# An eleventh one-hot table for the second half of the batch, dense columns loaded feature-major, and a new order of the last stages, in a recommendation tower

## What was changed

An eleventh table (of 1250 rows) is looked up by one-hot matmuls, but for tiles 2 and 3 alone, as a third `back`; for tiles 0 and 1 it is gathered as before. So tiles 2 and 3 have 15 gathers each, tiles 0 and 1 still 16, now in four groups. The ids of the eleventh table are spread, in half precision as the others, for 256 samples. The dense rows are handed over feature-major and loaded by two DMAs straight into both places in `cols`; their transposes and the two copies of them fall away. The order of steps changes: the groups of tile 2 that end its set stand behind `mlpd` and `mlp3`, two of tile 2's `mlpz` steps stand among the last groups of tile 3, and one fewer among tile 3's grams. Six matmuls instead of 14 stand ahead of the last `mlpz`.

```diff
-N_ONEHOT = 10
-SPLIT = N_ONEHOT - 2
+N_FULL = 10
+N_LATE = 1
+N_ONEHOT = N_FULL + N_LATE
+SPLIT = N_FULL - 2
 ONEHOT = sorted(range(len(ROWS)), key=lambda f: ROWS[f])[:N_ONEHOT]
-GATHERED = [f for f in range(len(ROWS)) if f not in ONEHOT]
-
-ORDER = [0] + [1 + f for f in ONEHOT + GATHERED]
-SIZES = (4, 4, 4, 3, 1)
-FROM = [sum(SIZES[:g]) for g in range(len(SIZES))]
-GROUPS = [GATHERED[a:a + k] for a, k in zip(FROM, SIZES)]
+GATHERED = ONEHOT[N_FULL:] + [f for f in range(len(ROWS)) if f not in ONEHOT]
+ORDER = [0] + [1 + f for f in ONEHOT[:N_FULL] + GATHERED]
+SIZES = [(4, 4, 4, 4), (4, 4, 4, 4), (4, 4, 4, 2, 1), (4, 4, 4, 2, 1)]
+
+
+def group(t, g):
+
+    a = (0 if t < TILES // 2 else N_LATE) + sum(SIZES[t][:g])
+    return range(a, a + SIZES[t][g])
+
+
 KMAX = max(ROWS[f] for f in ONEHOT) // TR
 KH = KMAX // 2
 WARM = 4
 WARM_ON = 3
-WARM_END = 14
+WARM_END = 6
...
-    onehot onehot dense onehot group onehot group onehot group onehot group group onehot onehot
+    onehot onehot onehot group onehot group onehot group onehot group onehot onehot
     group group front back group front
-    gram gram gram back gram gram group group gram back gram gram back
-    gram gram gram gram group mlpd gram gram gram gram group
-    mlpz mlpz group mlpz mlpz mlp2 mlp2 mlp2 mlp2 group group mlpd mlp3
+    gram gram gram back gram gram group gram back gram back gram
+    gram gram gram gram group mlpd gram back gram gram back gram group
+    mlpz mlpz mlpz mlpz mlp2 mlp2 mlp2 mlp2 group mlpd mlp3 group group
     gram gram gram mlpz gram gram mlpz gram mlpz gram gram mlpz group mlp2 mlp2 mlp2 mlp2 mlp3 mlpd group
-    group mlpz group group
-    gram gram gram mlpz gram gram mlpz gram gram mlpz gram
+    mlpz group mlpz group group
+    gram gram gram mlpz gram gram mlpz gram gram gram
     mlp2 mlp2 mlp2 mlp2 mlp3 mlpd
...
-        dense_sb = sb("dense_sb", [P, TILES, D])
...
+        def samples(j):
+
+            return BACK if j >= N_FULL else slice(0, TILES * P)
+
+        def reuse(engine, j):
+
+            if j >= N_FULL:
+                engine.wait_ge(s_back, j - 2 - SPLIT + 1)
+            elif j >= 2:
+                engine.wait_ge(s_ohused, 2 * (j - 1))
...
-            sp.dma_start(dense_sb[:], dense.rearrange("(p t) d -> p t d", t=TILES)).then_inc(s_dense, 16)
+            for c in (0, NF):
+                sp.dma_start(cols[:, c, 0:TILES * P], dense).then_inc(s_dense, 16)
...
-                for n, f in enumerate(GATHERED):
-                    nc.gpsimd.indirect_dma_start(
-                        emb[:, t, n, :], None, tables[f],
-                        bass.IndirectOffsetOnAxis(ap=ids_sb[:, t, f:f + 1], axis=0),
-                    ).then_inc(s_gather[t][max(g for g, a in enumerate(FROM) if a <= n)], 16)
+                for g in range(len(SIZES[t])):
+                    for n in group(t, g):
+                        f = GATHERED[n]
+                        nc.gpsimd.indirect_dma_start(
+                            emb[:, t, n, :], None, tables[f],
+                            bass.IndirectOffsetOnAxis(ap=ids_sb[:, t, f:f + 1], axis=0),
+                        ).then_inc(s_gather[t][g], 16)
...
-                nc.tensor.matmul(id_ps[j % 2][0:TR, :], pick_sb[:, j, :], ids_f16[:], start=True, stop=True
+                nc.tensor.matmul(id_ps[j % 2][0:TR, samples(j)], pick_sb[:, j, :], ids_f16[:, samples(j)], start=True, stop=True
...
-                if s[0] == "dense":
-                    claim()
-                    pe.wait_ge(s_const, 16)
-                    pe.wait_ge(s_dense, 16)
-                    for t in range(TILES):
-                        last = nc.tensor.transpose(bank_of(n)[:, t * P:(t + 1) * P], dense_sb[:, t, :], ident)
-                    last.then_inc(s_full, 1)
-                    n += 1
-                elif s[0] == "onehot":
+                if s[0] == "onehot":
...
+                    if s[1] + 2 < N_ONEHOT:
+                        spread_ids(s[1] + 2)
...
+                            pe.wait_ge(s_dense, 32)
...
-                if s[0] in ("onehot", "front") and s[1] + 1 < N_ONEHOT:
+                if s[0] in ("onehot", "front") and s[1] + 1 < N_FULL:
...
-                        if moves[n][0] == "dense":
-                            nc.scalar.activation(cols[:, NF, 0:TILES * P], column_in(n), ACT.Copy)
                         nc.scalar.activation(column_out(n), column_in(n), ACT.Copy).then_inc(s_act, 1)
+                    if s[0] == "back" and s[2] == 1 and N_FULL <= s[1] + 2 < N_ONEHOT:
+                        ids_down(s[1] + 2)
+                        part_hi(s[1] + 2)
+                        share(s[1] + 2)
...
+                elif s[0] == "back" and s[2] == 1 and N_FULL <= s[1] + 2 < N_ONEHOT:
+                    prepare(s[1] + 2)
...
-        given("dense", inputs["r_dense_features"]),
+        given("dense", np.asarray(inputs["r_dense_features"]).reshape(P, TILES, D).transpose(2, 1, 0).reshape(D, TILES * P)),
```

More of the change, by code:

```diff
@@ L91, in build @@
     ALU, ACT = mybir.AluOpType, mybir.ActivationFunctionType
+    every_group = [(t, g) for t in range(TILES) for g in range(len(SIZES[t]))]
     counts = {}
@@ L98, in build @@
         n = counts[kind] = counts.get(kind, -1) + 1
-        of = {"dense": (), "group": divmod(n, len(GROUPS)), "gram": divmod(n, SUBS), "front": (SPLIT + n,),
+        of = {"group": every_group[n] if kind == "group" else (), "gram": divmod(n, SUBS), "front": (SPLIT + n,),
               "back": (SPLIT + n // 2, n % 2), "mlpz": divmod(n, N1), "mlp2": divmod(n, 4)}
@@ L103, in build @@
     moves = [s[:2] if s[0] == "back" else s for s in steps
-             if s[0] in ("dense", "onehot", "front", "group") or s[0] == "back" and s[2] == 0]
+             if s[0] in ("onehot", "front", "group") or s[0] == "back" and s[2] == 0]
     def moved(s):
@@ L110, in before @@
     def before(s):
-        return [moved(x) for x in steps[:steps.index(s)] if x[0] in ("dense", "onehot", "front", "group", "back")]
+        return [moved(x) for x in steps[:steps.index(s)] if x[0] in ("onehot", "front", "group", "back")]
     evictions = [moved(s) for s in steps if s in moves or s[0] == "back" and s[2] == 1]
@@ L161, in build @@
         s_ids, s_const, s_dense, s_w1, s_w2 = map(sem, ("s_ids", "s_const", "s_dense", "s_w1", "s_w2"))
-        s_gather = [[sem(f"s_gather{t}_{g}") for g in range(len(GROUPS))] for t in range(TILES)]
+        s_gather = [[sem(f"s_gather{t}_{g}") for g in range(len(SIZES[t]))] for t in range(TILES)]
         s_table = [sem(f"s_table{i}") for i in range(TB)]
@@ L203, in complete @@
         def complete(t):
-            return [m for m, s in enumerate(moves) if s[0] in ("dense", "onehot", "front")
+            return [m for m, s in enumerate(moves) if s[0] in ("onehot", "front")
                     or s[0] == "back" and t >= TILES // 2 or s[0] == "group" and s[1] == t]
@@ L213, in filled @@
                 return (s_front if moves[n][0] == "front" else s_back), moves[n][1] - SPLIT + 1
-            return s_full, len([m for m in moves[:n + 1] if m[0] in ("dense", "group")])
+            return s_full, len([m for m in moves[:n + 1] if m[0] == "group"])
         def ktiles(j):
             return ROWS[ONEHOT[j]] // TR
+        def samples(j):
[5 more added lines that the diff above has]
+                engine.wait_ge(s_ohused, 2 * (j - 1))
         def half_rows(j, half):
@@ L237, in column_out @@
             if s[0] == "group":
-                at = 1 + N_ONEHOT + FROM[s[2]]
-                return cols[:, at:at + len(GROUPS[s[2]]), s[1] * P:(s[1] + 1) * P]
+                at = 1 + N_FULL + group(*s[1:]).start
+                return cols[:, at:at + SIZES[s[1]][s[2]], s[1] * P:(s[1] + 1) * P]
             if s[0] in ("front", "back"):
                 return cols[:, 1 + s[1], FRONT] if s[0] == "front" else cols[:, 1 + s[1], BACK]
-            return cols[:, 0 if s[0] == "dense" else 1 + s[1], 0:TILES * P]
+            return cols[:, 1 + s[1], 0:TILES * P]
         def column_in(n):
@@ L246, in column_in @@
             if s[0] == "group":
-                k = len(GROUPS[s[2]])
+                k = SIZES[s[1]][s[2]]
                 return bank_of(n)[:, 0:k * P].rearrange("d (f p) -> d f p", p=P)
@@ L393, in _ @@
                     claim()
[L394 to L397, removed]
+                    if (t, g) == (0, 0):
+                        pe.wait_ge(s_const, 16)
+                    pe.wait_ge(s_gather[t][g], 16 * SIZES[t][g])
+                    for i, f in enumerate(group(t, g)):
+                        last = nc.tensor.transpose(bank_of(n)[:, i * P:(i + 1) * P], emb[:, t, f, :], ident)
                     last.then_inc(s_full, 1)
@@ L403, in _ @@
                     if sub == 0:
+                        if t == 0:
+                            pe.wait_ge(s_dense, 32)
                         for by in (s_act, s_dve):
@@ L492, in ids_down @@
                         act.wait_ge(s_dist, 2 * (j - TB))
```

(21 more changed lines are left out.)

## The computation

```python
# ids: (512, 26); nine tables have 1000 rows, seven 1250, nine 12500, one 125000; all rows are 128 x f32
e = jnp.stack([tbl_f[ids[:, f]] for f in range(26)], axis=1)
combined = jnp.concatenate([dense[:, None, :], e], axis=1)          # (512, 27, 128)
z = jnp.einsum('bfd,bgd->bfg', combined, combined)[:, iu, ju]       # (512, 351)
h = jnp.concatenate([z, dense], axis=1)
h = jnp.maximum(h @ W_top1 + b_top1, 0.0)                           # 479 -> 512
h = jnp.maximum(h @ W_top2 + b_top2, 0.0)                           # 512 -> 256
y = h @ W_top3                                                      # 256 -> 1
```

## Where the time went without the edit

| | |
|---|---|
| time, three runs | 114.35 us (114.02 to 114.51) |
| profiled execution | 113.84 us, span 112.0 us |
| TensorE matmul busy | 104.5 us (93%) |
| VectorE, ScalarE busy | 52.0 us (46%), 52.6 us (47%) |
| GpSimd busy (64 gathers) | 65.3 us (58%), the last gather issued at 86.4 us |
| TensorE 0 to 80 us / 80 to 95 / 95 to 112 | 78.5 / 13.5 / 14.3 us busy |
| granted clock of TensorE, 80 to 95 us | 0.89 (1.00 in every other stretch) |
| chain that ended last | TensorE 70%, ScalarE 11%, DMA 9% |

### Profiler output for the unedited kernel

How to read it: one execution, slowest core, us unless ns; L and a number is a source line. 1 busy time by engine, 2 the same in 40 slices (tenths; PEclk the granted TensorE clock), 3 DMA queues, 4 the chain that set the end, 5 groups by cost and what they waited for, 6 DMA issues and landing times.

```text
span 112.0 us, 3577 instructions
## 1 busy us (share of the span) xinstructions
PE 104.5 (93%) x1531; PEld 85.0 (76%) x1531; DVE 52.0 (46%) x125; ACT 52.6 (47%) x85; POOL 65.3 (58%) x68
## 2 busy tenths in 40 slices
PE   4899999999999999989999799999998599999990
PEld 1276767668777687978899699997997498884980
DVE  5799693988989969950211220202041002320020
ACT  3537999999999999950301214300032401010110
POOL 0777777777777777777777777777777100000000
PEclk9999999999999999999999999999999958999999
DMA  3889997387899993122243543322353100132000
GB/s 60 258 239 236 246 227 224 79 233 165 212 286 218 271 225 102 47 56 57 69 122 97 130 102 89 81 60 67 92 126 82 47 6 6 41 76 40 0 0 1
DMA packets 10773, 13.37 MB, mean 119 GB/s; under 512 B 6291, under 2 KB 7955, under 8 KB 10758
## 3 DMA queue, kind: packets, MB, share of 16 engines
q1 hardware_dynamic: 8544, 8.85, 31.0%
q0 software_dynamic: 2048, 4.20, 15.0%
q10 hardware_dynamic: 166, 0.11, 0.6%
HBM read 12.22 MB, written 0.92 MB: 117 GB/s over the span
## 4 chain that ended last, share of the span: by engine, by line
PE 70%; ACT 11%; DMA 9%; issue 3%; SPq 2%; DVE 2%; ACTq 0%; DVEq 0%
PE gram L417 16%; PE ring L339 16%; PE h_ps L445 11%; PE h_ps L339 8%; PE h_ps L464 5%; DMA table<-tbl 5%; ACT distance L504 3%; PE ring L396 3%; PE h_ps L396 3%; PE ring L440 3%; PE h_ps L433 3%; ACT table_hi L518 3%; ACT cols L543 2%; DMA z_dram<-z 2%; DMA zt<-z_dram 2%
## 5 line engine op out<-in xcount | busy, mean ns | idle before, releaser
L309 POOL DMA_INDIRECT emb<-tbl,ids_sb x64 | 65.1, 1018 | 21.8 <-issue 19.2
L593 DVE TENSOR_SCALAR onehot<-ids_near 125x512 fp32r<-125x512 f32 x64 | 23.9, 431 | 5.1 <-ACT ids_near L493 5.1
L339 PE MATMUL ring<-onehot,table_hi 125*128 125x512 f32 (+1 forms) x64 | 19.6, 396 | 0.1
L417 PE MATMUL gram<-cols 128*27 128x28 f32 x1024 | 18.4, 237 | 1.0 <-ACT cols L543 0.8
L417 PEld LDWEIGHTS gram<-cols 128*27 128x27 f32 x1024 | 16.3, 146 | 3.1 <-ACT cols L543 1.2
L339 PE MATMUL ring<-onehot,table_lo 125*128 125x512 f32 (+1 forms) x64 | 17.8, 368 | 0.0
L620 DVE COPY z<-gram 128x224 f32<-128x224 f32 x8 | 3.1, 392 | 30.4 <-PE gram L417 30.4
L543 ACT ACTIVATE cols<-ring 128x512 f32<-128x512 f32 (+3 forms) x19 | 9.2, 500 | 15.9 <-PE ring L396 13.0
L445 PE MATMUL h_ps<-zt,w1z_sb 126*128 126x128 f32 (+1 forms) x96 | 14.0, 293 | 0.5 <-DMA zt<-z_dram 0.5
L339 PEld LDWEIGHTS ring<-onehot,table_hi 125*128 125x128 f32 x64 | 11.6, 196 | 3.3 <-ACT onehot L510 0.8
L580 DVE TENSOR_TENSOR table_lo<-table,table_hi 125x512 fp32r<-125x512 f32 (+1 forms) x20 | 13.9, 694 | 0.0
(11 more groups left out here) (42 smaller groups left out, 83.0 us busy)
## 6 DMA issues: line engine op xcount, KB each, us to landing
table<-tbl SPq DMA_DIRECT2D x8, 448.0 KB
emb<-tbl,ids_sb POOLq DMA_INDIRECT x64, 5.1
z_dram<-z SPq DMA_DIRECT2D x8, 112.0 KB, 1.9
w1z_sb<-w1z SPq DMA_DIRECT2D x1, 756.0 KB
zt<-z_dram SPq DMA_DIRECT2D x8, 94.5 KB
table<-tbl SPq DMA_DIRECT2D x1, 560.0 KB
w_sb<-w SPq DMA_DIRECT2D x1, 512.0 KB
table<-tbl SPq DMA_DIRECT2D x2, 224.0 KB
```

Of the source, the lines that this page charges most:

```text
L309: nc.gpsimd.indirect_dma_start(emb[:, t, n, :], None, tables[f], bass.IndirectOffsetOnAxis(ap=ids_sb[:, t, f:f + 1], axis=0),).then_inc(s_ ...
L339: last = nc.tensor.matmul(o, part[:, j % 2, row, :], onehot[:, (2 * j + half) % OHB, row - rows[0], some_ids], start=(row == 0 and part is ...
L417: last = nc.tensor.matmul(gram[half][32 * q:32 * q + NF, NC * g:NC * (g + 1)], cols[:, 0:NF, at], cols[:, :, at], start=True, stop=True, t ...
L593: last = nc.vector.tensor_scalar(onehot[:, h % OHB, c, :], ids_near[:, j % TB, :], float(row), None, ALU.is_equal)
```

## Measured

Run time went up by 0.58%.

The changed kernel took 114.89 us in the median of 20 runs (114.01 to 117.61), the kernel before 114.02 us (113.16 to 114.51, 20 runs). The ratio is 1.0058, with a 95% interval of 1.0032 to 1.0085: 0.7 us slower. Seven of the changed kernel's 20 executions, and none of the kernel before, took over 1.5% more than the fastest of their kernel; all ratios here leave such executions out, and by the medians of all 20 the difference is 0.9 us.

What follows compares the result with a forecast made beforehand. ScalarE was taken as the chain up to 22 us, TensorE as the bound from there to tile 2's last gram at 81 us. The terms +1.4 + 0.8 - 0.9 - 1.6 = -0.3 us gave 114.0 us, between 112.3 and 115.4.

Steps and rivals of the forecast that it cites:

- the table: TensorE, 22 to 81 us: two half passes of 1.4 us and id spreading, +3.0 us; two transposes fewer, about 0.3 us.
- the shorter filling: At the end: last reading lands at 102.4 us, six fillers end near then instead of mlpz starting at 104.1: -1.6 us.
- The new order: Last stages: uncovered copies +0.6 us, tile 3's gram 0.8 us farther off, one mlpz less in its gram stage -0.9 us.
- the dense copies: Up to 22 us: ScalarE is the chain and two copies of 0.6 and 0.5 us lie on it: -1.1 us.
- The first mlpd: Before tile 2's grams end: it waits for an older bank, not the copy of the group just ahead: -0.8 us.
- the uncovered copies: Ahead of tile 2's gram: the groups put right there leave their copies uncovered: +0.6 us.
- the late preparation: Way to the slower side: late preparation of the eleventh table holds up the backs, 115.4 us; slower had chance 0.25.
- The trip of tile 2: After tile 2's grams: about 6 us through DRAM; deferred group and second mlpz put tile 3's gram about 0.8 us farther.
- One mlpz less: Tile 3's gram stage: it has one mlpz less, -0.9 us.
- a fall of the clock: Near 91 us: the clock's fall was expected to stay; no size given.
- the prediction's other way: Larger pauses before tile 3's gram and last mlpz make the clock fall longer: 115.4 us; slower had chance 0.25.
- Two gathers fewer: GpSimd, up to tile 2's grams: not on the chain, so two gathers fewer are worth nothing by themselves.

Runs made afterwards that it cites:

- the shifted program: Changed kernel with its three 512-column filling matmuls at the start replaced by 88 of 28 columns, later TensorE instructions 170 places farther on: 115.61 us, median of 4 runs.

## Looking back

### Why the prediction was wrong

It forecast 114.0 us, 0.3 us less than the kernel before; measured was 0.7 us more, still inside its range.

**The main cause.** The eleventh one-hot table costs more than the rest of the change gives back. Without its one-hot matmuls, everything else of the change kept, the kernel takes 0.9904 of the time before instead of 1.0058: the table costs 1.8 us, give or take 0.6. Of the rest only the shorter filling is shown to earn something, 0.8 us alone on the kernel before (0.9927). The new order of the last stages costs time as well, how much is open (below).

**The steps that failed.** The table was charged with 2.7 us and cost less. What the sum missed are two gains: 1.1 us for the dense copies, which brought nothing, and 1.6 us for the shorter filling, which brought half. With these two and the table as measured, the prediction's own sum gives -0.3 + 1.1 + 0.8 - 0.9 = +0.7 us, the measured difference. Each of these terms is uncertain by 0.4 to 0.6 us and the order's share does not fit in, so the agreement is partly luck.

**The head.** The prediction took 1.1 us off because ScalarE's two dense copies stood on the chain. With the dense load alone changed on the kernel before, the ratio was 1.0023 (0.9984 to 1.0062): nothing. Two things were ready hardly earlier than the copies. One is TensorE: in the trace of the kernel before, by the modelled ends of its matmuls, it is idle for less than 0.1 us in all from 4.5 to 24.5 us, so a faster ScalarE could free little. The other is a DMA: the queue now holds two loads of 256 KB ahead of the third table, and ScalarE waits 0.3 to 1.0 us for that table in each of the eight traces with the early dense load, and in none of the three without it. With the dense load put behind the sixth table that wait vanished, and the median was no better (115.29 us; one of six executions took 112.79). The two profiled executions show no net gain either, the first gram starts at 50.60 us in both: TensorE's stretch from the ids spread behind the first table to those behind the fourth became 0.66 us shorter (13.96 us, now 13.30), but began 0.49 us later, and that start differs between 10.7 and 12.0 us in the eleven traces, with and without the dense change. How much each of these took isn't settled.

**The sum up to tile 2's last gram.** Forecast was 1.4 us later, seen 3.2. The failed head is 1.1 of it. The table's half passes took 1.39 us each, as forecast; of the two transposes that its gathers take away (0.3 us), only tile 2's lies ahead of this point. The first mlpd (the network's first layer on the dense rows), which no longer waits, earned its 0.8 (the wait of 0.78 us is gone), and the uncovered copies cost 0.53 us where 0.6 were forecast. In the kernel before:

```profile
62.90 1.13 PE L433 MATMUL h_ps<-cols,w1d_sb 128*128 128x128 f32 x8 [0.78 <-ACT cols L543]
```

In the changed kernel:

```profile
62.82 1.06 PE L449 MATMUL h_ps<-cols,w1d_sb 128*128 128x128 f32 x8
...
77.01 1.73 PE L432 MATMUL gram<-cols 128*27 128x28 f32 x96 [0.53 <-ACT cols L555]
```

New and not in the sum are a wait for tile 0's data and pauses of TensorE marked "issue". Behind the first gram these are 0.16 us before, in tile 2's gram; after, 0.19 ahead of that point and 1.23 behind it (the last section has where they stand). In the changed kernel VectorE prepares the eleventh table (from 54.2 to 57.8 us) ahead of the copy of tile 0's z, which starts at 57.7 us instead of 54.2; three stores then follow one another with 2.8, 3.9 and 4.1 us, and mlpz (the same layer on the products) of tile 0 waits 0.2 us (its weight load 0.45). The half passes of the table themselves start without a wait, so the late preparation that the prediction named as its way to the other side did not hold them up; nor did the clock fall.

**Tile 3's gram.** The trip of tile 2 was forecast to bring 0.8 us more before it, and brought 0.7 less (from the copy of z to the gram 7.8 us, 8.5 before): the store took 1.8 us, not 2.6, and the second mlpz filled time in which TensorE had stood still (its pauses there fell from 1.5 to 0.6 us). The gram stage then shrank by 1.0 us, as forecast, but not for the forecast's reason alone. One mlpz less is 0.9; a fall of the clock that the prediction expected to stay went away (granted 0.5 from 90 to 93 us before, 1.00 after), and a new pause of 0.56 us took most of that back: luck. That longer pauses make the clock fall, as the prediction's other way has it, no run shows: in the changed kernel it stayed at 1.00 behind the pause of 1.0 us ahead of the last mlpz too. The first mlpz in that stage of the kernel before, at the low clock, and the next:

```profile
91.18 1.65 PE L445 MATMUL h_ps<-zt,w1z_sb 127*128 127x128 f32 x6
...
93.83 0.94 PE L445 MATMUL h_ps<-zt,w1z_sb 127*128 127x128 f32 x6
```

The fall is missing too in the trace of the kernel before with fewer fillers (1.00 over the whole span), so it is no gain of the change.

**The last trip.** Forecast was 1.6 us less, because a reading of 2.4 us, taken from another tile, would end at 102.4. With the fillers cut alone, mlpz still waited until 3.4 us after that reading's issue, and the gain was 0.8 us. That term of the sum had the right mechanism and twice the right size. The traces show a difference beside the two readings: a 16 KB packet of the queue q8 starts 0.9 us behind the issue of the last one, and its rows move until 3.1 us after the issue; none starts near tile 2's, and its rows are through after 2.0 us. The other traces agree: with such a packet 0.1 to 1.4 us behind the issue, in ten of the eleven, the last reading's rows are through after 2.1 to 3.1 us, and tile 2's last reading, which has none from 0.5 us before to 4 us behind its issue in any, is through after 1.7 to 2.1. In the eleventh, that of the shifted program, none starts near the last reading either, and its rows were through after 1.7 us. In the changed kernel's trace even the 0.8 us went: from the copy of z to mlpz it took 6.9 us, 6.5 before. The mlpz moved out of the gram stage lets the second half of z be ready when SyncE's queue has only just stopped waiting for the first store (3.5 us), so the last store goes out 0.35 us late, and it takes 2.1 us instead of 1.7.

**The new order.** The prediction's terms for it (0.6, 0.8 and -0.9) make 0.5 us. With the old order of the end put back, the changed kernel takes 0.9871 of before by the four fastest of ten executions and 1.00 by the median of all. So the new order earned nothing, and may cost as much as the table: 0.8 us by the medians, 2.1 by the ratios. Moving back one mlpz alone gave 1.0026 by five of 13 executions and 1.014 by the median of all, which decides nothing. With the order's cost added, the single terms come to more than the 0.7 us measured, by 0.3 to 1.6 us. How the order's share divides stays open, and so does why the executions of most kernels with the change spread over 3 us and more.

**What the prediction had right.** Two gathers fewer are worth nothing that these runs resolve: taking them away, with the table's matmuls already gone, moved the ratio from 0.9904 to 0.9898.

### What to carry to other kernels

Work taken off the chain gives back only the distance to what arrives next; here an engine with less than 0.1 us of pause in 20 us stood right behind it, and two loads of 256 KB were put in front of the DMA that came next, so look for the second latest before counting a gain. Take the duration of a transfer from the stage in question (the reading taken at 2.4 us from one tile took 3.4 in another), and ask what else its queue is waiting for: here the last store went out 0.35 us late, behind the wait for the first. The trace of a kernel whose times spread over 3 us is one draw; only the ratio over many runs says what a change is worth, and where the times lie in two bunches, the ratio and the median of all belong side by side.

### What the runs showed of the hardware

On the queue that the profile calls q8 instruction, 12 packets of 16 KB move in each of ten traces, which have 3123 to 3181 instructions of TensorE (its sequencer's waits counted), and 13 in the trace of the shifted program, which has 3336. Only TensorE's program is longer there than in the changed kernel, so I take these packets to be its instructions. They go with how long a small store takes. Over the eleven traces there are 88 stores of 112 KB, 128 rows each. Every one of the 30 that took over 2.5 us (up to 4.3) had such a packet start between 0.3 us before and 2.0 us after its issue; the 52 without one took 1.7 to 2.5. Six with a packet in that stretch were quick all the same (1.7 to 1.9 us). The DMA records tell them apart. A packet takes 0.9 to 1.8 us. In 21 of the 30 slow stores exactly 8 rows, a sixteenth of the store, start only when the packet has ended, in eight more a larger part of the rows; in the last one (2.6 us) the packet had ended before any row was due, and it stays unexplained. In the six quick ones all rows had started before the packet. So these records show that the late rows start behind the packet; which of the core's 16 DMA engines moved what they do not tell, and by what means the packet would hold the rows up isn't shown. In the one run that moved the packets, tile 3's first store, slow in the changed kernel (3.5 us), took 1.7 us, and tile 2's two, quick there, took 3.6 and 2.9. The DMA view of the changed kernel from 96 to 100 us, around its slow store (GB/s in 40 slices, then packets, MB and share of the instruction queue):

```profile
GB/s 0 0 0 0 0 0 0 0 0 0 143 340 332 224 36 164 0 0 0 0 0 0 0 0 0 9 9 9 9 9 9 18 0 0 0 0 0 0 0 0
...
q8 instruction: 1, 0.02, 1.5%
```

All but 8 rows of the store are moved by 97.5 us. The instruction packet runs from 97.56 us for 0.99 us (its bytes stand in the view at its start), then the 8 rows follow one after another at some 9 GB/s, the last at 99.17 us. The same view of the last reading in the kernel with the shifted program, from 103.3 us on, has no instruction packet and no such tail:

```profile
GB/s 0 0 0 0 0 0 0 0 0 0 0 0 0 0 0 0 0 47 83 124 134 140 147 157 224 204 161 110 80 50 24 0 0 0 0 0 0 0 0 0
...
q1 hardware_dynamic: 518, 0.10, 22.2%
```

TensorE's own pauses stand at a fixed place too. Those marked "issue" behind the first gram, 31 of 0.1 to 1.1 us in the eleven traces, all lie 193 or 194 instructions behind a multiple of 256 of those that the trace has of TensorE, also in the kernel whose program was shifted. At the other 80 places of this kind behind the first gram there is no such pause. In the changed kernel the pauses ahead of 95.87 and of 99.86 us took 0.56 and 0.67 us, and between them lie 127 matmuls with their weight loads and two waits of the sequencer, 256 instructions in all. Why it pauses at some of these places and not at others, no run shows.
